# A two-layer graph block on one core: the first transposing transfers ahead of layer 1's weights, constants split by use, weight splits at other places

## The chip, the core and the metric

The kernel runs on one core of one Trainium2 chip. The metric is the device time of one execution in microseconds (us). The engines of the core are named as in the profile: PE (TensorE, matrix products), DVE (VectorE), ACT (ScalarE), POOL (GpSimd) and SP (SyncE, which here only issues transfers). SPq and ACTq are the two queues from which transfers are issued.

## What is computed

64 items of 128 rows by 384 columns, each with a 128x128 adjacency matrix. In short:

```
h = relu(layernorm(x))
for layer in 0, 1:                       # the graph layers, on h
    u = h @ h.T / sqrt(384);  a = softmax(u);  delta = a * adj
    attn = delta / (sum(delta) + 1e-10)
    ctx = (attn*upper) @ (h@Wl.T + bl) + diag(attn) * (h@Ws.T + bs) + (attn*lower) @ (h@Wr.T + br)
    h = relu(layernorm(ctx) * ln_w + ln_b)
x = x + h
h = relu(layernorm(x))
q, k, v = h@Wq+bq, h@Wk+bk, h@Wv+bv      # 12 heads of 32
scores = q@k.T / sqrt(32) + beta*adj, masked where adj is 0
out = x + softmax(scores) @ v
```

## The kernel before

The program is a software pipeline. Each engine has its own function `step(t, on)`, and `run_steps` calls it for 73 steps. In a step an engine works on up to ten items that are at different depths: `on[k]` says whether item t-k exists. The order of work within a step is written out by hand and is the same in every step, so that an engine always works its list off in order, and waits on semaphores (`wait_ge`) for the others. PE counts its own steps from the first similarity product. In the text, "item 1" is the second item, and "full steps" are those in which all depths are occupied. `[p]` picks one of two buffers by the item's parity.

The path of an item that matters here. In layer 0: `x_in[0]` is loaded (SP), `sum_junk` and `sq_junk[3]` give mean and variance (ACT), POOL makes `rstd[3]` and `h_rows[0]`, ACT rounds it to `halves[0]` HI (f16), DVE makes the LO half (`low_half`), and SP issues a transposing transfer of both halves into `hT[0]` (`transpose_halves`). PE then computes the similarity (L260) and three projections SELF, RIGHT, LEFT (L242, nine matmuls each). DVE takes `u_max`, ACT `u_nbias` and `e_rows`, DVE `delta`, PE transposes it (L316), DVE makes `deltaT` (L580), PE the context (L266, L267), DVE `ctx` (L764), `scaled` and `o_rows`, and then the same again for layer 1 with `halves[1]`, `hT[1]`, `delta[1]` (transposed at L299). After that come `x_mid`, `h_rows[1]`, `halves[2]`, `hT[2]` and the attention.

The weights need preparation. Nine matrices of 576 KB are loaded (`load_weights`, L159) into raw rooms; ACT scales and rounds each to `w_hi` (L406), DVE computes the rest `w_lo` (L564). Numbers 0 to 2 are those of layer 0, 3 to 5 those of layer 1, 6 to 8 those of the attention (Q, K, V). The constants are rows that are broadcast to 128 partitions: three biases of 192 KB (`bias3`, which ACT scales at L410), `gain` and `shift` per layer, `bv_rows`, and the small `bqk` and `beta_col`, which are written in elements of 4 bytes.

Before the change, ACT's queue loads weights 0 to 2 and then all five constants of layer 0, before ACT starts any computing. SP's queue loads two items of x, four adjacency tiles and the attention's constants; in its step 2 weights 3 to 5 and layer 1's constants; in its step 4 weights 6 to 8. The splits of three weights at a time stand behind item 0's half of layer 0 (step 2), of layer 1 (step 5) and of the attention (step 7), on ACT and on DVE.

## Time and profile before

| | |
|---|---|
| median of 3 runs | 1374.13 us (1373.51 to 1375.85) |
| profiled execution, own time | 1371.17 us |
| its span in the trace | 1369.4 us |
| PE busy | 1316.8 us, 96% of the span |
| DVE, ACT, POOL busy | 1093.3, 963.5, 385.3 us (80%, 70%, 28%) |
| transfers | 98.10 MB, 72 GB/s in the mean |

The profiled execution took 1.8 us more than its span, which lies around it, and 3.0 us less than the median of the runs. The times of all rows count from the start of the span. A row of the time order gives the start, the time taken, the engine (PEld is PE's weight load, SPq and ACTq are transfer issues), the source line, the operation, what is written and read, the number of instructions that were merged, and in brackets for how long the engine had been idle, and what ended it.

### The profile page before, as it was taken

The numbers are of one execution on the slowest core, as the hardware profiler recorded it, in microseconds if no ns is written. First come the engines' busy times: TensorE is split into PE (matmuls) and PEld (weight loads), VectorE is DVE, ScalarE is ACT, GpSimd is POOL, SyncE is SP. The second block draws the span as 40 slices with busy tenths as digits, with TensorE's granted clock in tenths as the row PEclk, the third lists the DMA queues.
The fourth block names the chain that finished last, engine by engine and source line by source line (L and its number), as shares of the span: only waits on it lengthen the run. The fifth ranks groups of instructions, "written<-read, shape, count | busy, mean of one in ns | idle before, by whom it ended". The sixth has DMA issues, their size and how long they took to land.

```text
span 1369.4 us, 38951 instructions
## 1 busy us (share of the span) xinstructions
PE 1316.8 (96%) x14080; PEld 937.9 (68%) x14080; DVE 1093.3 (80%) x4297; ACT 963.5 (70%) x3917; POOL 385.3 (28%) x907
## 2 busy tenths in 40 slices
PE   1889999999999999999999999999999999999996
PEld 1566776777777777677677677677677777777764
DVE  2778788888888888888888888878888888888874
ACT  3457677777777777777777777767777777776675
POOL 2423233223223223323313323323322322322210
PEclk9999999999999999999999999999999999999997
DMA  9232232323323223223223223222232323322210
GB/s 268 63 62 67 67 73 69 67 70 76 64 67 77 67 63 81 62 63 82 61 63 83 66 64 77 68 66 73 73 64 69 77 65 65 77 67 52 61 40 25
DMA packets 215217, 98.10 MB, mean 72 GB/s; under 512 B 161008, under 2 KB 215024, under 8 KB 215024
## 3 DMA queue, kind: packets, MB, share of 16 engines
q1 hardware_dynamic: 213104, 92.85, 28.1%
q10 hardware_dynamic: 1920, 2.75, 0.8%
q8 instruction: 112, 1.84, 0.6%
q14 instruction: 81, 0.66, 0.2%
HBM read 45.22 MB, written 12.58 MB: 42 GB/s over the span
## 4 chain that ended last, share of the span: by engine, by line
PE 93%; DVE 2%; ACT 1%; DMA 1%; SPq 1%; issue 0%; ACTq 0%; POOL 0%; POOLq 0%; DVEq 0%
PE bank L242 47%; PE bank L251 14%; PE bank L266 6%; PE bank L267 6%; PE bank L280 6%; PE bank L260 5%; PE bank L286 4%; PE bank L274 3%; PE bank L292 1%; DMA hT<-halves 1%; DVE w_lo L564 1%; PE bank L316 1%; PE bank L299 0%; DVE scores L590 0%; SPq L159 0%
## 5 line engine op out<-in xcount | busy, mean ns | idle before, releaser
L242 PE MATMUL bank<-w_hi,hT 128*128 128x384 f16 x2688 | 711.6, 328 | 0.6 <-DVE proj L664 0.6
L242 PE MATMUL bank<-w_lo,hT 128*128 128x384 f16 x1344 | 440.5, 328 | 0.0
L242 PEld LDWEIGHTS bank<-w_hi,hT 128*128 128x128 f16 x2688 | 264.0, 98 | 176.7 <-issue 16.3
L423 ACT ACTIVATE probs<-scores,s_nbias 128x128 f32<-128x128 f32 x768 | 296.2, 388 | 0.0
L251 PE MATMUL bank<-hT,w_hi 128*128 128x128 f16 x2304 | 202.1, 220 | 2.4 <-DMA hT<-halves 1.9
L590 DVE CUSTOM_DVE_ANT_0 scores<-bank,adj_bias 128x128 f32<-128x128 f32 x768 | 180.2, 283 | 23.0 <-PE bank L274 23.0
L251 PE MATMUL bank<-hT,w_lo 128*128 128x128 f16 x1152 | 198.3, 220 | 0.0
L242 PEld LDWEIGHTS bank<-w_lo,hT 128*128 128x128 f16 x1344 | 132.0, 98 | 83.0 <-issue 15.6
L251 PEld LDWEIGHTS bank<-hT,w_hi 128*128 128x128 f16 x2304 | 181.1, 99 | 3.9 <-DMA hT<-halves 3.1
L830 POOL TENSOR_SCALAR var_eps<-sq_sum,den 128x1 f32<-128x1 f32 x64 | 16.9, 264 | 564.1 <-ACT sq_junk L534 564.1
L423 ACT ACTIVATION_READ_ACCUMULATOR probs<-scores,s_nbias 128x1 f32 x768 | 144.6, 188 | 0.0
L280 PE MATMUL bank<-ident,probs 128*128 128x128 f32 x768 | 127.4, 275 | 5.1 <-ACT probs L423 4.5
L584 DVE SCALAR_TENSOR_TENSOR qT_lo<-bank,bqk,qT_hi 128x128 f16<-128x128 f32 x192 | 55.6, 345 | 92.1 <-ACT qT_hi L418 92.1
L260 PEld LDWEIGHTS bank<-hT 128*128 128x128 f16 x1152 | 75.4, 98 | 57.7 <-DMA hT<-halves 27.5
L251 PEld LDWEIGHTS bank<-hT,w_lo 128*128 128x128 f16 x1152 | 113.4, 98 | 0.0
L260 PE MATMUL bank<-hT 128*128 128x128 f16 x1152 | 85.7, 220 | 27.5 <-DMA hT<-halves 27.5
L280 PEld LDWEIGHTS bank<-ident,probs 128*128 128x128 f32 x768 | 95.7, 143 | 23.4 <-ACT probs L423 6.8
L266 PE MATMUL bank<-proj,deltaT 128*128 128x384 f32 x256 | 104.7, 491 | 4.6 <-DVE deltaT L580 4.6
L267 PE MATMUL bank<-proj,deltaT 128*128 128x384 f32 x256 | 104.2, 489 | 0.0
L418 ACT ACTIVATE qT_hi<-bank,bqk 128x128 f16<-128x128 f32 x192 | 56.5, 365 | 52.8 <-PE bank L251 52.8
L790 POOL TENSOR_SCALAR var_eps<-sq_sum 128x1 f32<-128x1 f32 x64 | 12.2, 190 | 287.5 <-ACT sq_junk L450 287.5
L534 ACT ACTIVATE sq_junk<-ctx,row_sum 128x384 bf16<-128x384 f32 x64 | 39.4, 615 | 72.7 <-DVE ctx L717 72.7
(112 smaller groups left out, 2635.5 us busy)
## 6 DMA issues: line engine op xcount, KB each, us to landing
x_in<-in_x SPq DMA_DIRECT2D x128, 192.0 KB, 2.5
adj_in<-in_adj SPq DMA_DIRECT2D x192, 64.0 KB, 2.1
out<-w_room SPq DMA_DIRECT2D x64, 192.0 KB, 2.0
hT<-halves SPq DMA_TRANSPOSE x192, 2.5
w_room<-in_L_gnn_Wl ACTq DMA_DIRECT2D x1, 576.0 KB, 4.6
w_room<-in_L_gnn_Wr ACTq DMA_DIRECT2D x1, 576.0 KB, 6.5
w_room<-in_L_gnn_Ws ACTq DMA_DIRECT2D x1, 576.0 KB, 8.0
scores<-in_L_gnn_Wl SPq DMA_DIRECT2D x1, 576.0 KB, 9.8
```

The lines of the kernel that those rows point to most:

```text
L242: last = nc.tensor.matmul(dst[:, 0:D], h[:, a, k, :], w_part[b][:, n, k, :], start=(k == 0 and (a, b) == (HI, HI)), stop=(k == KT - 1 and ...
L251: last = nc.tensor.matmul(dst[:, m * S:(m + 1) * S], w_part[a][:, n, k, m * 128:(m + 1) * 128], h[:, b, k, :], start=(k == 0 and (a, b) == ...
L260: last = nc.tensor.matmul(dst[:, 0:S], h[:, a, k, :], h[:, b, k, :], start=(k == 0 and (a, b) == (HI, HI)), stop=(k == KT - 1 and (a, b) = ...
L266: nc.tensor.matmul(dst[:, 0:D], dT[:, 0, :], prj[:, LEFT, :], start=True, stop=False)
L267: nc.tensor.matmul(dst[:, 0:D], dT[:, 1, :], prj[:, RIGHT, :], start=False, stop=True).then_inc(done, 1)
L274: last = nc.tensor.matmul(dst[r][:, k * S:(k + 1) * S], q[a][quad, k, :], k_[b][quad, k, :], start=((a, b) == (HI, HI)), stop=((a, b) == ( ...
L280: last = nc.tensor.transpose(dst[:, k * S:(k + 1) * S], probs[s][:, r, k, :], ident[:, :])
L286: last = nc.tensor.matmul(dst[r * HD:(r + 1) * HD, k * S:(k + 1) * S], v_rows[s][:, h * HD:(h + 1) * HD], probsT[s][:, r, k, :], start=Tru ...
L418: last = nc.scalar.activation(dst[HI][:, m, :], b[:, m * S:(m + 1) * S], ACT.Identity, bias=bqk[:, j, m:m + 1])
L423: last = nc.scalar.activation(probs[s][:, r, k, :], scores[s][:, r, k, :], ACT.Exp, bias=s_nbias[s][:, r, k:k + 1], scale=A_SCALE, accum_o ...
L584: last = nc.vector.scalar_tensor_tensor(dst[LO][:, m, :], b[:, m * S:(m + 1) * S], bqk[:, j, m:m + 1], dst[HI][:, m, :], ALU.add, ALU.subt ...
L590: last = nc.vector.tensor_tensor_reduce(out=scores[s][:, r, k, :], in0=b[:, k * S:(k + 1) * S], in1=adj_bias[s][:, :], scale=1.0, scalar=- ...
```

## The change

Five edits, in words:

1. SP's step 2 no longer issues weights 3 to 5 and layer 1's constants. They are issued in its step 4, behind the transposing transfer of item 1, together with two adjacency tiles and the attention's constants, which were issued in step 0 before. Weights 6, 7 and 8 are issued one by one in steps 5, 6 and 7, each behind a transposing transfer.
2. Layer 0's constants are issued from SP's queue in step 0, not from ACT's.
3. The semaphore of a layer's five constants becomes two: one for the three biases, for which ACT's scaling waits, and one for `gain` and `shift`, for which DVE's first `scaled` waits.
4. The splits of weights 3 to 5 move from item 0's half of layer 1 (step 5) to a place behind item 2's half of layer 0 (step 4). Those of weights 6, 7 and 8 move from step 7 to steps 5, 6 and 7, one each.
5. Two pairs of waits change their order (DVE's before `delta[0]`, POOL's before `var_eps[1]`).

The core of the diff:

```diff
@@ SP, step
             if is_step(t, 0):
...
                 for i in range(2):
-                    for j in (0, 2):
-                        sp.dma_start(adj_in[j][i][:, :], rows_of(adj, i)).then_inc(adj_loaded[j][i], 16)
-                load_attention_constants()
+                    sp.dma_start(adj_in[0][i][:, :], rows_of(adj, i)).then_inc(adj_loaded[0][i], 16)
+                load_biases(0)
+                load_norm_constants(0)
...
                 transpose_halves(hT[0][p[3]], halves[0][p[3]], hT_landed[0][p[3]])
+            if is_step(t, 4):
+                load_weights(sp, 3, 6)
+                for i in range(2):
+                    sp.dma_start(adj_in[2][i][:, :], rows_of(adj, i)).then_inc(adj_loaded[2][i], 16)
+                load_biases(1)
+                load_norm_constants(1)
+                load_attention_constants()
+            if is_step(t, 5):
+                load_weights(sp, 6, 7)
+            if is_step(t, 6):
+                load_weights(sp, 7, 8)
+            if is_step(t, 7):
+                load_weights(sp, 8, 9)
...
                 sp.dma_start(x_in[0][p[0]][:, :], rows_of(x, t)).then_inc(x_loaded[0][p[0]], 16)
-            if is_step(t, 2):
-                load_weights(sp, 3, 6)
-                load_graph_constants(sp, 1)
-            if is_step(t, 4):
-                load_weights(sp, 6, 9)
@@ ACT
-            act.wait_ge(graph_consts_loaded[l], 16 * N_GRAPH_CONSTS)
+            act.wait_ge(biases_loaded[l], 16 * 3)
...
-                if is_step(t, 7):
-                    split_weights(6, 9)
-                    scale_bqk()
...
+            if is_step(t, 4):
+                split_weights(3, 6)
+                scale_bias3(1)
+            if is_step(t, 5):
+                split_weights(6, 7)
+                scale_bqk()
+            if is_step(t, 6):
+                split_weights(7, 8)
+            if is_step(t, 7):
+                split_weights(8, 9)
...
-                if is_step(t, 5):
-                    split_weights(3, 6)
-                    scale_bias3(1)
...
         load_weights(act, 0, 3)
-        load_graph_constants(act, 0)
@@ DVE
-                if is_step(t, 7):
-                    split_weights(6, 9)
...
+                if is_step(t, 5):
+                    dve.wait_ge(norm_consts_loaded[0], 16 * 2)
                 dve.wait_ge(neg_mean_made[0], n[5])
...
-                if is_step(t, 5):
-                    split_weights(3, 6)
...
+            if is_step(t, 4):
+                split_weights(3, 6)
+            if is_step(t, 5):
+                split_weights(6, 7)
+            if is_step(t, 6):
+                split_weights(7, 8)
+            if is_step(t, 7):
+                split_weights(8, 9)
             if on[3]:
                 dve.wait_ge(u_done[0], n[3])
```

SP's queue at its steps 2 and 3, before. `hT0_0` is the transposed input of item 0, `x_in0_0` there the x of item 2, and the semaphore `low_made0` counts the low halves of layer 0.

```order
L217 DMA x_in0_0<-in_x 128x384 [waits h_made0]
L159 DMA scores_0<-in_L0_gnn_Wl 128x3x384
L159 DMA scores_1<-in_L0_gnn_Wr 128x3x384
L159 DMA probs_0<-in_L0_gnn_Ws 128x3x384
L166 DMA bias3<-in_L0_gnn_bl 128x384
L166 DMA bias3<-in_L0_gnn_br 128x384
L166 DMA bias3<-in_L0_gnn_bs 128x384
L168 DMA gain<-in_L0_gnn_ln_w 128x384
L168 DMA shift<-in_L0_gnn_ln_b 128x384
L183 DMA_TRANSPOSE hT0_0<-halves0_0 128x6x128 [waits low_made0]
L217 DMA x_in0_1<-in_x 128x384 [waits h_made0]
L183 DMA_TRANSPOSE hT0_1<-halves0_1 128x6x128 [waits low_made0]
```

The same place now, from the end of step 0 (layer 0's last four constants) to item 1's transposing transfer:

```order
L171 DMA bias3<-in_L0_gnn_br 128x384
L171 DMA bias3<-in_L0_gnn_bs 128x384
L175 DMA gain<-in_L0_gnn_ln_w 128x384
L175 DMA shift<-in_L0_gnn_ln_b 128x384
L232 DMA x_in0_0<-in_x 128x384 [waits h_made0]
L185 DMA_TRANSPOSE hT0_0<-halves0_0 128x6x128 [waits low_made0]
L232 DMA x_in0_1<-in_x 128x384 [waits h_made0]
L185 DMA_TRANSPOSE hT0_1<-halves0_1 128x6x128 [waits low_made0]
```

The eight transfers of layer 1 no longer stand between item 2's x and the first transposing transfer; five constants of layer 0 stand ahead of both. Next, SP's queue from item 1's transposing transfer to item 2's, before:

```order
L183 DMA_TRANSPOSE hT0_1<-halves0_1 128x6x128 [waits low_made0]
L217 DMA x_in0_0<-in_x 128x384 [waits h_made0]
L159 DMA probs_1<-in_L1_gnn_Wq 128x3x384
L159 DMA probsT_0<-in_L1_gnn_Wk 128x3x384
L159 DMA probsT_1<-in_L1_gnn_Wv 128x3x384
L226 DMA adj_in0_0<-in_adj 128x128 [waits delta_made0]
L183 DMA_TRANSPOSE hT0_0<-halves0_0 128x6x128 [waits low_made0]
```

And now, the end of that stretch; three weights, two adjacency tiles and three biases stand ahead of these rows:

```order
L175 DMA gain<-in_L0_gnn_ln_w 128x384
L175 DMA shift<-in_L0_gnn_ln_b 128x384
L178 DMA bv_rows<-in_L1_gnn_bv 128x384
L180 DMA bqk<-in_L1_gnn_bq 128x3x1
L181 DMA bqk<-in_L1_gnn_bk 128x3x1
L182 DMA beta_col<-in_L1_gnn_beta 128x1
L232 DMA x_in0_0<-in_x 128x384 [waits h_made0]
L236 DMA adj_in0_0<-in_adj 128x128 [waits delta_made0]
L185 DMA_TRANSPOSE hT0_0<-halves0_0 128x6x128 [waits low_made0]
L159 DMA probs_1<-in_L1_gnn_Wq 128x3x384
```

The x of item 4 (`x_in0_0` here) stood directly behind item 1's transposing transfer; now fourteen transfers stand between them. Last, DVE's step 5 before, in which item 0 gets its low half of layer 1 (`halves1_0`) and item 1 its `deltaT`:

```order
L658 SCALAR_TENSOR_TENSOR scaled0_0<-ctx0_0,neg_mean0_0,gain 128x384 [waits neg_mean_made0]
L675 SCALAR_TENSOR_TENSOR o_rows_0<-scaled0_0,rstd0_0,shift 128x384 [waits rstd_made0,scaled_made0]
L690 TENSOR_TENSOR proj0_1<-bank1,bias3 128x384 [waits proj_done0_0]
L568 SCALAR_TENSOR_TENSOR halves1_0<-o_rows_0,halves1_0 128x384 [waits high_made1]
L564 SCALAR_TENSOR_TENSOR w_lo<-scores_0,w_hi 128x1152 [waits w_hi_made]
L564 SCALAR_TENSOR_TENSOR w_lo<-scores_1,w_hi 128x1152 [waits w_hi_made]
L564 SCALAR_TENSOR_TENSOR w_lo<-probs_0,w_hi 128x1152 [waits w_hi_made]
L580 TENSOR_TENSOR deltaT0_1<-bank6,tri 128x256 [waits dT_done0]
```

And DVE now, from the end of step 4 on:

```order
L581 SCALAR_TENSOR_TENSOR halves0_0<-h_rows0_0,halves0_0 128x384 [waits high_made0]
L577 SCALAR_TENSOR_TENSOR w_lo<-scores_0,w_hi 128x1152 [waits w_hi_made]
L577 SCALAR_TENSOR_TENSOR w_lo<-scores_1,w_hi 128x1152 [waits w_hi_made]
L577 SCALAR_TENSOR_TENSOR w_lo<-probs_0,w_hi 128x1152 [waits w_hi_made]
L746 TENSOR_REDUCE u_max0_1<-bank4 128x1 [waits u_done0]
L785 SCALAR_TENSOR_TENSOR ctx0_0,row_sum0_0<-proj0_0,diag0_0,bank1 128x384 [waits ctx_done0]
L584 ISA delta0_1,delta_sum0_1<-e_rows0_1,adj_in0_1 128x128 [waits adj_loaded0_1,e_made0]
```

The three splits have left the place ahead of item 1's `deltaT` and stand ahead of item 1's `u_max` and item 0's `ctx`.

## Rows read from the trace of the kernel before

**Rows 1.** The page: busy times; transfers of x, 192 KB each, us to landing.
```profile
PE 1316.8 (96%) x14080; PEld 937.9 (68%) x14080; DVE 1093.3 (80%) x4297; ACT 963.5 (70%) x3917; POOL 385.3 (28%) x907
...
x_in<-in_x SPq DMA_DIRECT2D x128, 192.0 KB, 2.5
```

**Rows 2.** PE's waits from 27 to 100 us: total, times, longest.
```profile
PE bank L260 <- DMA hT<-halves: 27.5, 1, 27.5
...
PE bank L266 <- DVE deltaT L580: 4.6, 1, 4.6
PE bank L299 <- DVE delta_sum L571: 3.5, 1, 3.5
PE bank L242 <- DVE proj L664: 0.6, 1, 0.6
```

**Rows 3.** Stretches: bounds, length, busy by engine (instructions), clock, DMA, GB/s.
```profile
47.40:52.50 5.10, 5.10 (x16) 2.60 (x17) 1.44 (x6) 1.25 (x5) 0.52 (x2) 0.57 0.50 125
52.50:69.80 17.30, 17.30 (x119) 10.92 (x116) 13.63 (x40) 8.58 (x29) 8.00 (x19) 1.00 0.18 45
```

**Rows 4.** All engines in order of time, 0 to 19 us.
```profile
5.66 0.49 SPq L180 DMA_DIRECT2D beta_col<-in_L_gnn_beta  x1
...
6.59 0.52 ACT L547 ACTIVATE sum_junk<-x_in 128x384 bf16<-128x384 f32 x1
...
10.40 0.56 DVE L568 SCALAR_TENSOR_TENSOR halves<-h_rows,halves 128x384 f16<-128x384 f32 x1 [10.40 <-ACT halves L495]
...
11.37 3.90 DVE L564 SCALAR_TENSOR_TENSOR w_lo<-w_room,w_hi 128x1152 f16<-128x1152 f32 x3 [0.41 <-ACT w_hi L406]
...
17.78 1.16 ACT L410 ACTIVATE bias<-bias 128x1152 f32<-128x1152 f32 x1 [4.34 <-DMA shift<-in_L_gnn_ln_b]
...
18.43 2.70 SPq L183 DMA_TRANSPOSE hT<-halves  x1
```

**Rows 5.** Three more stretches, as in rows 3; the last number is GB/s.
```profile
2.00:9.00 7.00, 0.00 (x0) 0.00 (x0) 0.00 (x0) 3.63 (x8) 1.06 (x4) 1.00 1.02 353
9.00:17.80 8.80, 0.00 (x0) 0.00 (x0) 4.45 (x4) 3.89 (x7) 2.22 (x4) 1.00 0.95 169
...
17.80:27.50 9.70, 0.00 (x0) 0.00 (x0) 0.56 (x1) 2.77 (x6) 1.40 (x3) 1.00 1.09 308
```

**Rows 6.** Transfers issued from 0 to 50 us: queue, size, us to landing.
```profile
bv_rows<-in_L_gnn_bv SPq DMA_DIRECT2D x1, 192.0 KB, 8.0
...
beta_col<-in_L_gnn_beta SPq DMA_DIRECT2D x1, 0.5 KB, 12.4
```

**Rows 7.** DVE in order of time, 38 to 46 us.
```profile
38.33 0.29 DVE L571 CUSTOM_DVE_ANT_0 delta<-e_rows,adj_in 128x128 f32<-128x128 f32 x1
...
43.11 2.63 DVE L564 SCALAR_TENSOR_TENSOR w_lo<-scores,w_hi 128x1152 f16<-128x1152 f32 x2 [0.50 <-ACT w_hi L406]
```

**Rows 8.** The chain that ended last, in order of time: start, us, what.
```profile
47.39 1.65 PE bank L266 x2
49.04 1.28 PE bank L267 x2
50.32 2.23 PE bank L242 x9
...
74.65 3.04 PE bank L242 x9
77.90 3.64 PE bank L251 x54
...
95.65 1.46 PE bank L242 x9
97.55 3.02 PE bank L251 x54
100.90 0.65 PE bank L266 x2
```

**Rows 9.** DVE in order of time, from 68 us.
```profile
68.35 0.56 DVE L568 SCALAR_TENSOR_TENSOR halves<-h_rows,halves 128x384 f16<-128x384 f32 x1
```

More of the change, by code:

```diff
@@ L110, in graph_block_program @@
     w_loaded, w_hi_made, w_lo_made = sem("w_loaded", 9), sem("w_hi_made"), sem("w_lo_made")
-    graph_consts_loaded, att_consts_loaded = sem("graph_consts_loaded", 2), sem("att_consts_loaded")
+    biases_loaded, norm_consts_loaded, att_consts_loaded = sem("biases_loaded", 2), sem("norm_consts_loaded", 2), sem("att_consts_loaded")
     memsets_made, fills_made = sem("memsets_made"), sem("fills_made")
@@ L162, in row @@
         return a[l:l + 1, :].broadcast_to([128, D])
-    def load_graph_constants(queue, l):
-        for m, b in ((LEFT, bl), (RIGHT, br), (SELF, bs)):
-            queue.dma_start(bias3[:, l, m, :], row(b, l)).then_inc(graph_consts_loaded[l], 16)
-        for dst, src in ((gain, ln_w), (shift, ln_b)):
-            queue.dma_start(dst[:, l, :], row(src, l)).then_inc(graph_consts_loaded[l], 16)
     block = nc.Block()
@@ L174, in _, with load_biases, load_norm_constants @@
     def _(sp):
+        def load_biases(l):
+            for m, b in ((LEFT, bl), (RIGHT, br), (SELF, bs)):
+                sp.dma_start(bias3[:, l, m, :], row(b, l)).then_inc(biases_loaded[l], 16)
+        def load_norm_constants(l):
+            for dst, src in ((gain, ln_w), (shift, ln_b)):
+                sp.dma_start(dst[:, l, :], row(src, l)).then_inc(norm_consts_loaded[l], 16)
         def load_attention_constants():
@@ L233, in _ @@
             sp.wait_ge(out_stored[s], 16 * (ITEMS // 2))
-    N_GRAPH_CONSTS, N_ATT_CONSTS = 5, 4
+    N_ATT_CONSTS = 4
     @block.tensor
@@ L495, in step @@
                 nc.scalar.activation(halves[0][p[2]][:, HI, :], h_rows[0][p[2]][:, :], ACT.Relu).then_inc(high_made[0], 1)
-                if is_step(t, 2):
-                    split_weights(0, 3)
-                    scale_bias3(0)
+            if is_step(t, 2):
+                split_weights(0, 3)
+                scale_bias3(0)
+            if is_step(t, 4):
[8 more added lines that the diff above has]
+                split_weights(8, 9)
             if on[8]:
@@ L603, in step @@
             if on[4]:
+                dve.wait_ge(e_made[0], n[4])
                 dve.wait_ge(adj_loaded[0][p[4]], loads[4])
-                dve.wait_ge(e_made[0], n[4])
                 mask_delta(e_rows[0][p[4]], adj_in[0][p[4]], delta[0][p[4]], delta_sum[0][p[4]], delta_made[0])
@@ L722, in step @@
                 low_half(h_rows[0][p[2]], halves[0][p[2]], low_made[0])
-                if is_step(t, 2):
-                    split_weights(0, 3)
+            if is_step(t, 2):
+                split_weights(0, 3)
+            if is_step(t, 4):
[6 more added lines that the diff above has]
+                split_weights(8, 9)
             if on[3]:
@@ L731, in step @@
             if on[6]:
+                if is_step(t, 6):
+                    dve.wait_ge(norm_consts_loaded[1], 16 * 2)
                 dve.wait_ge(neg_mean_made[1], n[6])
@@ L827, in step @@
                 denominator(den[1][p[7]], e_sum[1][p[7]], delta_sum[1][p[7]], den_made[1], den_sq_made[1], n[7])
+                pool.wait_ge(den_sq_made[1], n[7])
                 pool.wait_ge(sq_sum_made[1], n[7])
-                pool.wait_ge(den_sq_made[1], n[7])
                 nc.gpsimd.tensor_scalar(var_eps[1][p[7]][:, :], sq_sum[1][p[7]][:, :], 1.0 / D ** 3, den[1][p[7]][:, 1:2],
```

## The prediction

> **What bounds the kernel now.** I read the page first: PE is busy for 1316.8 of 1369.4 us [rows 1]. The other 52.6 us are idle time of PE, and the list of its waits shows where the part lies that a change at the start can reach [rows 2]: 27.5 us until the first transposed input lands, 4.6 us for item 1's `deltaT`, and 3.5 + 0.6 us in DVE's step 7. Then I read stretches between and behind these stops. From 52.5 to 69.8 us PE is busy without a gap at the full clock (1.00, that is 2.4 GHz), whereas from 47.4 to 52.5, right after the 4.6 us stop, the granted clock is 0.57 in the mean, so mostly its lower level of 1.2 GHz [rows 3]. So a stop costs twice: its idle time, and the slow work behind it. Full steps are PE's work alone; nothing in the change touches that work. The change is thus worth what it does to PE's stops in the first 85 us, and all later work moves along.
>
> **Step 1: when the first transposed input lands.** Before, item 0's low half is ready at 10.96 us (10.40 + 0.56), but its transposing transfer is issued at 18.43, behind eight transfers of layer 1, and lands at 27.5 [rows 2, 4]. Now the issue follows the low half directly. The table load and the first mean start up to 2.9 us earlier too, since ACT issues five transfers less ahead of them, so the issue comes at some 8 to 9 us. But the data ahead of it remain. On SP's queue stand two x (384 KB), two adjacency tiles (128 KB), five constants (960 KB) and item 2's x (192 KB), and ACT's queue has three weights (1728 KB): 3392 KB or 3.47 MB. The engines of the transfers moved 353 GB/s from 2 to 9 us, 169 GB/s from 9 to 17.8 (broadcast constants and elements of 4 bytes), and 308 GB/s from 17.8 to 27.5 (weights, broadcasts, transposing) [rows 5]. Up to 9 us that makes 2.47 MB; the last 1.0 MB is broadcasts above all and takes 3.3 us at 308 or 5.9 at 169. I take the slow rate, as these are the same constants in the same place: item 2's x lands at 14.9, and the transposed input 1 us later (estimate), at 16.0; the bounds are 13.3 and 17. The weights' low parts, which took 3.9 us for three [rows 4], are ready at about 13, and do not bind. PE starts at 16.0 where it started at 27.5: 11.5 us earlier.
>
> The trace shows SP's queue working in order: the transposing transfer waited 9 us behind constants issued before it. The Trainium skill says why (DMA: Bandwidth & Descriptors, Queues, rings and completion order): each issuing queue has one ring per transfer engine, consumed in ring order, and an engine takes turns between rings. By that rule edit 2 works against the change, for it takes 960 KB from ACT's ring and sets them ahead of item 2's x and of the first transposing transfer. Had they stayed on ACT's ring, the transfer would have only SP's other 704 KB ahead of it, and PE would start at the weights' 13; by the rule and the new order it is the 16.0 of the sum.
>
> **Step 2: what is late next.** ACT's order is fixed. After layer 0's biases it takes item 2's mean and square, then item 1's high half; DVE's low half follows. For item 0 the whole way from mean to low half took 4.4 us (6.59 to 10.96) [rows 4], POOL's part included; here POOL's part is done, and I take 2.7. Item 1's transposing transfer is so issued at 17.6, in time for PE, and the first of the fourteen transfers of the new burst at some 18.9. Behind them on the same queue stands item 4's x, for which ACT waits (L547) before it computes item 1's `u_nbias` and `e_rows`; item 2's transposing transfer stands behind that. The burst with this x is 3204 KB, 3.28 MB. Its data begin 2 us after the issue (estimate: a lone x takes 2.5 us to land [rows 1], of which 0.5 is moving at 353 GB/s), at 20.9. At 308 GB/s that is 10.7 us: 31.6. The elements of 4 bytes come on top: `beta_col` was issued three issues of 0.5 us after `bv_rows` and took 12.4 us to land against 8.0, so 6.0 us lay between their landings [rows 4, 6], part of which was the other queue's broadcasts, which are absent here. Nothing to 6.0, then; I take 2.5. Item 4's x lands at 34.1. The bounds: 30.2 (353 GB/s, nothing for the small ones) and 40.8 (the 1.18 MB of broadcasts at 169, 3.2 us more, and 6.0).
>
> In the meantime PE has 13 us of work without it, and a stop of about 2 us, because item 0's `ctx` now stands behind three splits on DVE, which wait for weights that land at 23 to 26 us. It is then idle until item 1's `delta`, 2.4 us after the x: 36.5 (mean, `u_nbias`, `e_rows`, `delta`, some 0.6 each at most). Before, that `delta` was at 38.33 [rows 7]. So most of the 11.5 us is given back at this place: 1.8 are left.
>
> **Step 3: the first split stop goes.** Before, three splits from 43.11 on kept `deltaT` of item 1 until 47, nearly 9 us after `delta` [rows 7], and PE's context waited 4.6 us for it [rows 2]. Now they are done earlier. The way from `delta` over `scaled`, `o_rows` and the low half of layer 1 took 4.3 us before the splits came; `deltaT` follows, and the context starts at 36.2 + 4.7 = 40.9, where it started at 47.4: 6.5 us. The slow clock behind the stop cost 1.65 + 1.28 - 2 x 0.65 = 1.6 us in the context and 2.23 - 1.46 = 0.8 in the next projection [rows 8]. PE then has been working for 4 us since its own stop, about as long as before it took to be at the full clock again, so I count these 2.4 us as gained. Together 8.9 us at the end of that projection.
>
> **Step 4: the second split stop.** It cost 3.5 + 0.6 us of idle time [rows 2], 3.04 - 1.46 = 1.6 in a projection and 3.64 - 3.02 = 0.6 in Q and K [rows 8]: 6.3 us. Now each of DVE's steps 5, 6 and 7 has one split (1.3 us) instead. The one of step 6 stands ahead of layer 1's `scaled`, so the whole way to item 0's `halves[2]` is up to 1.3 us later, in a stretch where DVE is busy for 13.6 of 17.3 us [rows 3]. With the low half ending at 68.9 + 1.3 [rows 9], `delta` of layer 1 comes 0.7 us after PE wants it, and the biased SELF projection, behind it, another 1.1. The one of step 7 stands ahead of the scores' bias, for which a projection waits with no slack: 0.7. So 2.5 us stay, and 3.8 are gained. Weights 6 to 8 are each issued some 4 to 6 us ahead of their split, about what an unburdened 576 KB takes; I count no wait.
>
> **Edits at nothing.** The separate semaphore of the norm constants is long past when `scaled` comes. The two swapped pairs of waits lie on DVE and POOL, which sit idle in every full step; without that cover a wait's handling costs below 0.1 us an item, 6 us in all at most, of either sign.
>
> **The sum.** 6.5 + 2.4 + 3.8 = 12.7. On the profiled execution's 1371.2 that gives 1358.5; the median of the runs lies 3.0 above it, so 1361.5 in the median.
>
> **Rivals.**
> - *The burst is no obstacle.* Item 4's x lands before ACT asks for it (about 30.5, when the biases are scaled). Then item 1's `delta` is 4 us earlier: a gain of 17, 1357. For it: the bound of 30.2. Against: it needs the best rate seen, and broadcasts never showed it.
> - *The burst is slower.* Constants at 169 GB/s and the small elements at 6.0 us set the x at 40.8, 6.7 later: a gain of 6, 1368. For it: these constants did just that before. Also here: single splits that cost more than 2.5 us.
> - *It does nothing:* the x lands at 46, and the wait on SP's queue is only moved from the first transposing transfer to the burst: 1374. Against: 46 is past the upper bound.
> - *Slower.* One mechanism, at the same place: if `bqk`'s elements hold the queue for the 12.4 us that `beta_col` took in all, and the broadcasts are slow, the x lands at 31.6 + 3.2 + 12.4 = 47.2, PE's stop lasts 17 us, and with the slow clock after it the time is 1375. It decides from an x at 50 us, 1378. Against: most of the 12.4 was spent behind other data.
>
> **How the numbers follow.** The sum as worked out (gain 9 to 15) 0.45; no obstacle, 15 to 22, 0.18; slower burst, 3 to 9, 0.22; nothing, 0.09; slower 0.06. A measurement here tells about 0.2% (2.7 us) from no change. Faster 0.85, same 0.09, slower 0.06. The likeliest case alone spans 1359 to 1365; the range takes in most of its neighbours: 1354 to 1369.
>
> **What the profile after would show.** PE's first instruction near 16 us; its longest stop after that near 31 to 36 us, ended by item 1's `delta`, with ACT's L547 (now L561) before it released by an x transfer; no stop at `deltaT`; the stops of step 7 below 2 us together; full steps of PE unchanged. I am wrong in step 1 if PE starts before 13 or after 18, in step 2 if ACT does not wait for item 4's x, in step 4 if PE stops for over 3 us between 55 and 75, and altogether if full steps change their length.

## Result and the profile after

| | before | after |
|---|---|---|
| median | 1374.41 us (1373.51 to 1375.85, 4 runs) | 1355.63 us (1354.58 to 1358.76, 4 runs) |
| ratio after / before | | 0.9866, 95% interval 0.9847 to 0.9885 |
| profiled execution | 1371.17 us, span 1369.4 | 1358.76 us, span 1357.0 |

The change made the kernel 18.8 us faster in the median; the sum of the prediction was 12.7. The profiled execution of before was faster than all four runs in the table and that of after the slowest of its own, so the two spans differ by 12.4 us only. Two executions with a lower mean granted clock, one of before (0.848, 1553.35 us) and the profiled one of e9 (0.944, 1387.26 us), are left out of all ratios. All that follows reads where in the spans the time lies.

The page of after, busy times (answers to [rows 1]):

```profile
PE 1318.0 (97%) x14080; PEld 938.0 (69%) x14080; DVE 1093.8 (81%) x4297; ACT 964.6 (71%) x3917; POOL 386.8 (29%) x907
```

PE's waits from 0 to 100 us after (line waited for: total, times, longest; answers to [rows 2]):

```profile
PE bank L270 <- DMA hT<-halves: 15.7, 1, 15.7
PE bank L326 <- DVE delta_sum L584: 2.5, 1, 2.5
PE bank L276 <- DVE deltaT L593: 1.6, 1, 1.6
PE bank L252 <- DVE ctx L785: 1.2, 1, 1.2
PE bank L252 <- DVE s_max L603: 0.7, 1, 0.7
PE bank L252 <- DVE proj L677: 0.4, 1, 0.4
```

PE starts 11.8 us earlier (15.7 against 27.5). In place of the 4.6 us at `deltaT` stand three stops, 5.3 us together: for item 0's `ctx` (1.2), for item 1's `delta` (2.5) and still for `deltaT` (1.6). Of 4.1 us in step 7, 1.1 are left.

The chain of after in order of time (start, us, what; answers to [rows 8]):

```profile
38.34 1.65 PE bank L276 x2
39.99 1.28 PE bank L277 x2
41.27 1.90 PE bank L252 x9
...
61.18 1.62 PE bank L252 x9
...
62.91 3.03 PE bank L261 x54
...
82.85 3.01 PE bank L261 x54
```

Read it against [rows 8] line by line: the context of item 1 starts at 38.34 instead of 47.39 (9.1 us earlier), Q and K of item 0 at 62.91 instead of 77.90 (15.0), Q and K of item 1 at 82.85 instead of 97.55 (14.7). This last row is called the marker below: behind it full steps follow. From one marker to the end of the span the profiled executions of all kernels, that of e9 aside, took between 1271.7 and 1274.7 us, whatever was changed (before 1271.9 and 1273.6, after 1274.2 and 1274.5), so the marker is the better measure of what an edit does, and the medians say whether it arrives in the time. The marker itself differed by 1.9 us between two profiles of after and by 0.3 to 0.7 between those of before and of e7, so differences of markers below 2 us say nothing by themselves.

### The profile page after: what moved, and what is told of

Read it like the earlier page. It is cut to its first block, busy times and chain, and to the rows that moved or that the text cites. A ratio compares the mean times of both kernels' runs of the same rounds, so it can differ in the third digit from the quotient of the medians.

```text
span 1357.0 us, 38953 instructions
## 1 busy us (share of the span) xinstructions
PE 1318.0 (97%) x14080; PEld 938.0 (69%) x14080; DVE 1093.8 (81%) x4297; ACT 964.6 (71%) x3917; POOL 386.8 (29%) x907
## 4 chain that ended last, share of the span: by engine, by line
PE 93%; DVE 2%; DMA 2%; ACT 1%; SPq 1%; issue 0%; POOL 0%; POOLq 0%; DVEq 0%; ACTq 0%
PE bank L252 47%; PE bank L261 14%; PE bank L290 6%; PE bank L276 6%; PE bank L277 6%; PE bank L270 4%; PE bank L296 4%; PE bank L284 3%; PE bank L302 1%; DMA x_in<-in_x 1%; PE bank L326 0%; DMA hT<-halves 0%; PE bank L309 0%; DVE scores L603 0%; DMA probs<-in_L_gnn_Wq 0%
## 5 line engine op out<-in xcount | busy, mean ns | idle before, releaser
L270 PE MATMUL bank<-hT 128*128 128x128 f16 x1152 | 85.7, 220 | 15.7 <-DMA hT<-halves 15.7
```

Of the source, the lines that this page charges most:

```text
L270: last = nc.tensor.matmul(dst[:, 0:S], h[:, a, k, :], h[:, b, k, :], start=(k == 0 and (a, b) == (HI, HI)), stop=(k == KT - 1 and (a, b) = ...
```

## Experiments

Every kernel ran on a chip together with the one before. A time is a median; "marker" is the start of the first 54 products of Q and K for item 1 in the profiled execution.

| kernel | median us | ratio to before, 95% | marker us |
|---|---|---|---|
| before, profiled twice | 1374.4 | | 97.55, 97.83 |
| after | 1355.63 | 0.9847 to 0.9885 | 82.85 |
| after, again | 1357.31 | 0.9857 to 0.9884 | 80.95 |
| e1 order only | 1367.45 | 0.9934 to 0.9961 | 91.80 |
| e2 splits only | 1365.09 | 0.9916 to 0.9943 | 88.68 |
| e3 constants on ACT's queue | 1357.27 | 0.9860 to 0.9894 | 81.16 |
| e4 item 4's x first | 1356.48 | 0.9854 to 0.9881 | 82.66 |
| e5 attention's splits together | 1362.07 | 0.9891 to 0.9918 | 87.08 |
| e6 gain and shift later | 1354.49 | 0.9837 to 0.9864 | 79.42 |
| e7 reordered, twice | 1351.09, 1350.83 | 0.9810 to 0.9837, 0.9817 to 0.9844 | 76.80, 76.11 |
| e8 splits spread | 1353.56 | 0.9834 to 0.9869 | 79.49 |
| e9 high half first | 1350.95 | 0.9819 to 0.9846 | not comparable |

### e1 and e2: the two halves of the change apart

e1 has all issue orders of after, but weights 3 to 8 split at their old places:

```diff
             if on[7]:
+                if is_step(t, 7):
+                    split_weights(6, 9)
...
             if on[5]:
+                if is_step(t, 5):
+                    split_weights(3, 6)
...
-            if is_step(t, 4):
-                split_weights(3, 6)
-            if is_step(t, 5):
-                split_weights(6, 7)
-            if is_step(t, 6):
-                split_weights(7, 8)
-            if is_step(t, 7):
-                split_weights(8, 9)
```

> All issue orders of the change, the splits of weights 3 to 8 left at their old places (step 5 and step 7). My theory (each stop has its own price, read from the stage where it stands): PE starts at 15.7 us as after the change, item 4's x lands at 32 and item 1's delta comes at 33.4, but the three splits then stand ahead of deltaT again, so the context starts at about 42.5 (before 47.4, after 38.3), and the stop of step 7 is back (6 us). 5 us faster than before, so some 10 us slower than the changed kernel. Rival (the early start is worth its 11.9 us by itself): 12 us faster than before.

e2 is the kernel before with the opposite edit alone (the same lines with their signs turned) and its old issue order.

> The kernel before with the splits alone at their new places. My theory: PE starts at 27.5 us; w_lo of weights 3 to 5 ends near 40, so item 1's u_max is 4 us later and its delta comes at 41.2 instead of 38.3, but deltaT is no longer behind the splits: the context starts at 45.7 instead of 47.4; the stop of step 7 falls from 4.2 us to about 1. In all 6 to 7 us faster than before. With e1 that leaves some 3 us that only both together give. Rival (the splits were no price, only the late start was): within 2 us of before.

PE's waits of e1, then of e2, 0 to 100 us:

```profile
PE bank L270 <- DMA hT<-halves: 15.7, 1, 15.7
PE bank L326 <- DVE delta_sum L580: 5.6, 1, 5.6
PE bank L276 <- DVE deltaT L589: 4.4, 1, 4.4
PE bank L309 <- DVE delta_sum L580: 3.5, 1, 3.5
```
```profile
PE bank L260 <- DMA hT<-halves: 28.6, 1, 28.6
PE bank L242 <- DVE ctx L772: 1.2, 1, 1.2
PE bank L266 <- DVE deltaT L584: 1.2, 1, 1.2
```

The order alone brings the whole early start, but 5.6 us of it go to item 1's `delta` at once and both split stops stay: 5.8 us at the marker, where 5 were expected. The places alone bring 8.9, where 6 to 7 were expected, although PE started 1.1 us later (28.6) than in the first profile of before. So both halves bring something alone, and both rivals, 12 us for the order and nothing for the places, are refuted. Whether the halves simply add up is not shown. At the marker their sum is 14.6 us, against 14.7 for the whole change in the first pair of profiles and 16.9 in the second. In the medians, against those of before on the same chip, it is 6.4 + 8.8 = 15.2 against 18.8 and 18.1, which leaves some 3 us that only both together give, as the expectation of e2 had it. The 3.5 us stop of step 7 comes with the three splits and goes with them in both orders. In e2 the granted clock is 1.00 in the whole ramp, which is part of its 8.9.

### e3 and e6: what the start waits for

e3 gives layer 0's five constants back to ACT's queue:

```diff
@@ SP, step 0
-                load_biases(0)
-                load_norm_constants(0)
@@ ACT, ahead of the steps
         load_weights(act, 0, 3)
+        for m, b in ((LEFT, bl), (RIGHT, br), (SELF, bs)):
+            act.dma_start(bias3[:, 0, m, :], row(b, 0)).then_inc(biases_loaded[0], 16)
+        for dst, src in ((gain, ln_w), (shift, ln_b)):
+            act.dma_start(dst[:, 0, :], row(src, 0)).then_inc(norm_consts_loaded[0], 16)
```

> The changed kernel with layer 0's five constants issued from ACT's queue again. By ring order (a queue's transfers go in order, the two queues take turns) the first transposed input lands 2 us earlier, at 13.3 to 14, since 960 KB less stand ahead of it on its queue; ACT's first instruction is 2.9 us later again, w_lo is ready at 15.3, so the first projection gains nothing. Whole time within 2 us of the changed kernel, 0.5 us slower as my best guess. Rival (only the bytes in flight count, not the queue): the input lands at 15.7 or later.

e6 leaves the biases where after has them, and issues `gain` and `shift` of layer 0 in the burst of step 4:

```diff
                 load_biases(0)
-                load_norm_constants(0)
...
                 load_biases(1)
+                load_norm_constants(0)
                 load_norm_constants(1)
```

> The changed kernel with layer 0's gain and shift (384 KB) issued only behind item 1's transposing transfer. If what sets the first input's landing is the sum of bytes ahead of it on both queues at the rate seen there, it lands 1.3 (308 GB/s) to 2.3 us (169 GB/s) earlier, at 13.4 to 14.4. If something else sets it (the weights on ACT's queue, landing at 10.9), it stays at 15.7. The ramp's later stops hang on item 4's x, behind as many bytes as before, so no more than 1 us of it is left at the end.

The first wait of PE in e3, and in e6:

```profile
PE bank L268 <- DMA hT<-halves: 15.8, 1, 15.8
```
```profile
PE bank L270 <- DMA hT<-halves: 13.4, 1, 13.4
```

With the constants on the other queue the start does not move, and with 384 KB less ahead it comes 2.3 us earlier, which is what 384 KB take at 169 GB/s (2.3). Against all six profiles with the full bytes ahead, which start at 15.4 to 16.1, it is 2.0 to 2.7 us. SP's issues of e3, then of after (start, us of the issue):

```profile
9.76 0.33 SPq L230 DMA_DIRECT2D x_in<-in_x  x1
10.99 1.32 SPq L185 DMA_TRANSPOSE hT<-halves  x1
```
```profile
7.42 0.33 SPq L232 DMA_DIRECT2D x_in<-in_x  x1
8.73 2.00 SPq L185 DMA_TRANSPOSE hT<-halves  x1
```

In e3 ACT issues five transfers more before it starts computing, so item 0's halves and the transposing transfer are 2.3 us later; it then lands 4.8 us after its issue, where in after it takes 6.9. The late issue does not explain the landing alone: with the 2.5 us of a full step the transfer would have landed at 13.5, not 15.8. ACT's last constant, issued at 4.80, landed 9.6 us later, at 14.4, and SP's queue moved no data from 9 to 12.5 us, although its x was issued at 9.76. The figure is that of the expectation's rival, by which only the bytes in flight count and the input lands at 15.7 or later. e3 does not separate the two, because it changed the queue and the issue time together.

The share of the transfer engines misleads here. The stretch from 10 to 11 us in e3, in after, and in the second profile of after (the clock, the DMA share and GB/s stand last):

```profile
10.00:11.00 1.00, 0.00 (x0) 0.00 (x0) 0.56 (x1) 1.00 (x2) 0.89 (x2) 1.00 0.25 94
```
```profile
10.00:11.00 1.00, 0.00 (x0) 0.00 (x0) 1.00 (x2) 0.18 (x2) 0.00 (x0) 1.00 1.07 144
```
```profile
10.00:11.00 1.00, 0.00 (x0) 0.00 (x0) 1.00 (x2) 0.04 (x1) 0.00 (x0) 1.00 0.42 157
```

By the first profile of after one would say that its engines were full and those of e3 not. The second profile of the same kernel has a share of 0.42 at 157 GB/s, and its first input landed at 15.4 all the same. So the share does not tell which of the two is held by the backlog. Edit 2 is worth nothing by itself: the start is the same, and the median of e3 lies between those of the two runs of after. e6 shows that fewer bytes ahead help; it takes them off SP's queue and off the sum of both queues at once, so it does not decide for the queue either.

e6 kept more than was expected. No more than 1 us was to be left at the end, and its median is 2.8 us below that of after on the same chip (1354.49 for 1357.31). The burst behind item 1's transposing transfer is issued 1.6 us earlier too (17.02 for 18.58), and the context of item 1 starts at 36.69.

### e4 and e5: item 4's x, and the three splits of the attention

e4 issues item 4's x ahead of the burst:

```diff
             if is_step(t, 4):
+                sp.wait_ge(h_made[0], n[2])
+                sp.dma_start(x_in[0][p[0]][:, :], rows_of(x, t)).then_inc(x_loaded[0][p[0]], 16)
                 load_weights(sp, 3, 6)
...
-            if on[0] and t >= 2:
+            if on[0] and t >= 2 and t != 4:
```

> The changed kernel with item 4's x issued ahead of the burst of weights and constants. Theory a (item 4's x is the only wait there): item 1's delta comes at 31 instead of 33.4 and the context starts 2.4 us earlier, at 35.9; 2.5 us faster than the changed kernel. Theory b (weight 6 is late next: ACT's split of it, which stands ahead of item 0's high half of layer 1, waits for its landing at 35.7): delta comes at 31, but the high half still at 36.4 and the context at 37.9; 0.5 us faster at most. I hold b.

Its waits of PE:

```profile
PE bank L272 <- DMA hT<-halves: 17.9, 2, 15.8
PE bank L254 <- DVE ctx L787: 1.7, 1, 1.7
PE bank L278 <- DVE deltaT L595: 0.8, 1, 0.8
```

The stop for `delta` (2.5) is gone, and in its place item 2's transposed input is waited for (17.9 - 15.8 = 2.1). But the context of item 1 starts at 38.18, where it started at 38.34 and 38.28, and what sets this start is not that transfer. ACT and DVE of e4:

```profile
35.52 1.16 ACT L418 ACTIVATE w_hi<-probs 128x1152 f16<-128x1152 f32 x1 [2.50 <-DMA probs<-in_L_gnn_Wq]
```
```profile
31.36 0.29 DVE L586 CUSTOM_DVE_ANT_0 delta<-e_rows,adj_in 128x128 f32<-128x128 f32 x1 [1.34 <-ACT e_rows L447]
37.23 0.56 DVE L583 SCALAR_TENSOR_TENSOR halves<-o_rows,halves 128x384 f16<-128x384 f32 x1 [2.29 <-ACT halves L525]
```

Item 1's `delta` comes at 31.36, 2.1 us earlier. ACT then waits 2.50 us for weight 6, splits it ahead of item 0's high half of layer 1, DVE's low half waits 2.29 us for that half, and `deltaT` stands behind it, so that the context is where it was. This is the expectation's theory b, whose figures were 31, 36.4 and 37.9; the high half started at 36.69. So in after two ways lead to `deltaT` and are ready at nearly the same time, one from item 4's x and one from weight 6, and to speed up one alone gives 0.1 to 0.2 us.

e5 is after with weights 6 to 8 split together at the old place in step 7 (the lines of e1's diff that name 6 to 9), and weights 3 to 5 at the new one.

> The changed kernel with the three splits of the attention's weights (6 to 8) at their old place in step 7. Theory a (they are the whole stop of step 7, and spreading them costs little): the stop of 3.5 + 0.6 us returns with its slow clock, Q and K of item 1 start 6 us later than in the changed kernel (82.9 to 89), 6 us slower in all. Theory b (my prediction's sizes: one by one they still cost 2.5 us): 4 us slower.

```profile
PE bank L309 <- DVE delta_sum L580: 3.5, 1, 3.5
PE bank L326 <- DVE delta_sum L580: 2.6, 1, 2.6
```

In PE's waits of e5 the old stop of step 7 is back. Splitting one by one is worth 1362.07 - 1357.31 = 4.8 us against the second run of after, on the same chip. That lies between the expectation's two figures, 6 and 4; the prediction had 3.8. At the marker it is 6.1 against the second profile of after and 4.2 against the first.

### After once more

> The changed kernel once more, for a second profile and five more times beside before. The start up to the steady part should repeat to 0.3 us (first input at 15.7, context of item 1 at 38.3, Q and K of item 1 at 82.9); what is left of the time behind that point, 1274.2 us of span in its first profile and 1271.8 in that of before, hangs on the granted clock of the last 35 us, so I expect a median ratio nearer to 0.989 (the ramp's 14.7 us) than to 0.9866.

The chain of this second profile, to be set against the first one's 1.65, 1.28 and 1.90, and its waits:

```profile
38.28 0.91 PE bank L276 x2
39.20 0.65 PE bank L277 x2
39.84 1.46 PE bank L252 x9
```
```profile
PE bank L326 <- DVE delta_sum L584: 2.9, 1, 2.9
PE bank L252 <- DVE ctx L785: 1.7, 1, 1.7
PE bank L276 <- DVE deltaT L593: 0.3, 1, 0.3
```

The context starts at the same time to 0.06 us, but the same 13 instructions take 3.02 us instead of 4.83. The granted clock tells why: in the first profile it falls to 0.50 at 35.2 us and is back at 1.00 at 42.0, in the second it falls at 34.2 and is back at 37.6, ahead of the context. So in the second profile PE did most of its work between `delta` and the context at the lower level, which left only 0.3 us of stop at `deltaT`, and the context at the full one. Of the 2.4 us that the forecast counted for the clock, the first profile shows 0.3, the second 2.1. Both parts of the expectation that were to repeat failed by this: the marker came at 80.95 instead of 82.9, and the ratio of the medians was 0.9870, nearer to 0.9866 than to 0.989.

### e7, e8 and e9: what else the queue holds

e7 issues weights 3 to 5 as early as their rooms are free, at the end of SP's step 3, then in step 4 item 4's x, layer 1's biases and layer 0's `gain` and `shift`; all that is needed later stands behind weight 6:

```diff
@@ SP, step 0
-                load_norm_constants(0)
@@ SP, step
             if is_step(t, 4):
-                load_weights(sp, 3, 6)
...
+                sp.dma_start(x_in[0][p[0]][:, :], rows_of(x, t)).then_inc(x_loaded[0][p[0]], 16)
                 load_biases(1)
-                load_norm_constants(1)
-                load_attention_constants()
+                load_norm_constants(0)
             if is_step(t, 5):
                 load_weights(sp, 6, 7)
+                load_attention_constants()
...
+                load_norm_constants(1)
...
+            if is_step(t, 3):
+                load_weights(sp, 3, 6)
```

> A version of the changed kernel with another order on SP's queue: gain and shift of layer 0 later, weights 3 to 5 ahead of item 1's transposing transfer, item 4's x ahead of the constants, item 2's transposing transfer and weight 6 ahead of the attention's constants. If what held the changed kernel were the landings of item 4's x and of weight 6, item 1's delta comes at 30 instead of 33.4, now set by u_max, which stands behind DVE's splits until 29, and the context starts at 34.6 instead of 38.3: 4 us faster than the changed kernel, 5 with the clock. If the landings are only passed on to another transfer of the same burst: within 1 us of it.

> The kernel of e7_reordered once more, on the same chip as e9_halves_first. If the ramp repeats, its Q/K of item 1 starts within 1 us of 76.80 and the median lies at 1350 to 1353.

Its waits of PE (first run), and ACT at the same place:

```profile
PE bank L273 <- DMA hT<-halves: 13.1, 1, 13.1
PE bank L273 <- ACT e_rows L448: 2.0, 1, 2.0
PE bank L279 <- DVE deltaT L596: 1.1, 1, 1.1
```
```profile
35.61 0.52 ACT L564 ACTIVATE sum_junk<-x_in 128x384 bf16<-128x384 f32 x1 [4.67 <-DMA x_in<-in_x]
```

Item 1's `delta` is no longer waited for, and neither is weight 6; item 5's x, behind the attention's constants, is next. The granted clock stays at 1.00 in the whole ramp. e7 is the fastest kernel of the study, with e9 level with it, and it beats before and after: its markers lie 4.2 to 6.7 us ahead of those of after, and both times its median is some 24 us below that of before on the same chip.

e8 is e7 with item 5's x ahead of those constants, and with the splits of weights 3 and 4 on DVE set between the projections of item 0:

```diff
@@ SP, step 5
                 load_weights(sp, 6, 7)
+                sp.wait_ge(h_made[0], n[2])
+                sp.dma_start(x_in[0][p[0]][:, :], rows_of(x, t)).then_inc(x_loaded[0][p[0]], 16)
                 load_attention_constants()
...
@@ DVE
                 take_diag(delta[0][p[4]], diag_junk[0], diag[0][p[4]], diag_made[0])
+                if is_step(t, 4):
+                    split_weights(3, 4)
...
+                if is_step(t, 4):
+                    split_weights(4, 5)
...
-                split_weights(3, 6)
+                split_weights(5, 6)
```

> The reordered version (e7) with two further edits: DVE's splits of weights 3 and 4 stand one by one in its gaps between item 0's projections, only that of weight 5 ahead of u_max and ctx; and item 5's x is issued ahead of the attention's constants. In e7 ctx of item 0 (1.2 us), deltaT (1.1) and, behind item 5's late x, e_rows (2.0) stopped PE. If these stops are what the splits and the queue's order leave, they go: up to 4 us faster than e7, item 1's context at 30.3 instead of 31.9, Q and K of item 1 at 73 instead of 76.8. If the stops only move again to the next transfer or split: within 1 us of e7.

e8's wait of PE, and ACT in order of time:

```profile
PE bank L281 <- DVE deltaT L598: 3.9, 1, 3.9
```
```profile
29.22 1.16 ACT L421 ACTIVATE w_hi<-probs 128x1152 f16<-128x1152 f32 x1 [1.57 <-DMA probs<-in_L_gnn_Wq]
32.23 0.21 ACT L429 ACTIVATE bqk<-bqk 128x6 f32<-128x6 f32 x1 [1.85 <-DMA beta_col<-in_L_gnn_beta]
32.34 0.51 ACT L528 ACTIVATE halves<-o_rows 128x384 f16<-128x384 f32 x1
```

Two stops of e7 are gone and a larger one has come: ACT waits for weight 6 and for the small constants ahead of item 0's high half of layer 1, DVE's low half waits for that half, and `deltaT` stands behind it. e8 came out 2.5 us above e7 in the median (the intervals of the ratios just touch) and 2.7 to 3.4 at the marker, where up to 4 below was expected. e9 tests this reading by moving the two behind the high half:

```diff
-            if is_step(t, 5):
-                split_weights(6, 7)
-                scale_bqk()
...
                 nc.scalar.activation(halves[1][p[5]][:, HI, :], o_rows[p[5]][:, :], ACT.Relu).then_inc(high_made[1], 1)
+            if is_step(t, 5):
+                split_weights(6, 7)
+                scale_bqk()
```

> This is the kernel of e8_spread_splits with one change on ACT: in step 5 the high half of item 0 (layer 1) stands ahead of the split of weight 6 and of the scaling of bqk, not behind both. If what cost e8 its gain is that the wait for bqk's and beta_col's small elements (1.85 us) and for weight 6 (1.57) held ACT ahead of that high half (theory A), DVE's low half no longer waits 3.3 us, the stop at deltaT falls from 3.9 us to below 1, the context starts 3 us earlier (near 31), and the Q/K of item 1 starts at 74 to 76 against 79.49: 1349 to 1351 in the median. If the split parts between the projections are what costs (theory B), the stop stays above 3 us and the time at 1353 to 1355.

```profile
PE bank L275 <- DMA hT<-halves: 15.9, 2, 13.3
PE bank L281 <- DVE deltaT L598: 1.4, 2, 0.7
```

The stop at `deltaT` ahead of item 1's context falls from 3.9 to 0.7 us (the other 0.7 is ahead of item 0's), DVE's low half no longer waits, and the context starts at 30.05 instead of 33.83: theory A holds for the stop. But 15.9 - 13.3 = 2.6 us are now waited for item 2's transposed input, which SP issues at 31.97, behind x and constants. In this profile the granted clock is 0.95 also where the other profiles have 1.00, so its marker is not compared, only what waits for what. The other four executions took 1350.6 to 1354.3 us, in the median 1350.95 (1351.31 with the profiled one), which is the time of e7. Against e8 that is 2.6 us less, but the intervals of the two ratios overlap, so the gain in time is not shown.

### Before once more

> The kernel before, for a second profile. Its ramp should repeat: first input at 27.5 us, stops of 4.6 and 3.5 us, Q and K of item 1 at 97.6 to within 0.5 us except for the granted clock behind a stop, which differed by 1.9 us between two profiles of the changed kernel. The span behind that point was 1271.8 us, the shortest of all profiles so far (up to 1274.7), though no kernel changes anything there: I expect 1273 to 1275 this time.

All of it came as expected: the first input at 27.7, the same stops, the marker at 97.83, 0.3 us from the first, and 1273.6 us behind it. The median is 1374.17, the ratio 0.9990 to 1.0008.

## Why the prediction was right, step by step

**Direction and mechanism: right, the size near the edge of the range.** 1361.5 us was forecast, 1355.6 came, within 1354 to 1369 but outside the 1359 to 1365 of the likeliest case. The gain of 18.8 falls into the band from 15 to 22 that had a chance of 0.18, not into the sum's own from 9 to 15. Behind the ramp nothing changed: Q and K of a later item start at 219.67 in the trace of before and at 204.97 in that of after, still 14.7 us apart.

**Step 1, the start: right, 15.7 for 16.0.** Item 2's x was to land at 14.9 and landed there. This term rests on bytes and rates, and e6 agrees with it in amount (2.3 us for 384 KB). The two stretches of after that answer to [rows 5]:

```profile
2.00:9.00 7.00, 0.00 (x0) 0.00 (x0) 0.56 (x1) 5.31 (x12) 2.84 (x8) 1.00 1.03 344
9.00:15.60 6.60, 0.00 (x0) 0.00 (x0) 4.02 (x3) 4.10 (x7) 0.31 (x1) 1.00 1.08 218
```

What the text made of queue order failed: it said that with the constants on ACT's queue PE would start at 13, and e3 started at 15.8. It overlooked that these issues delay ACT's own first work, by 2.3 us at the transposing transfer, and that leaves another 2.3 us open, since the transfer would otherwise have landed at 13.5. Of the rule of the Trainium skill (DMA: Bandwidth & Descriptors, Queues, rings and completion order), no run here shows whether it holds: the landing at 15.8 is what the rival said, by which only the bytes count.

**Step 2, item 4's x: right in place, pessimistic in size.** ACT's wait for it is there, and DVE's behind it:

```profile
32.19 0.52 ACT L561 ACTIVATE sum_junk<-x_in 128x384 bf16<-128x384 f32 x1 [2.41 <-DMA x_in<-in_x]
...
35.69 1.16 ACT L416 ACTIVATE w_hi<-probs 128x1152 f16<-128x1152 f32 x1 [0.60 <-DMA probs<-in_L_gnn_Wq]
...
36.85 0.51 ACT L523 ACTIVATE halves<-o_rows 128x384 f16<-128x384 f32 x1
```
```profile
33.42 0.29 DVE L584 CUSTOM_DVE_ANT_0 delta<-e_rows,adj_in 128x128 f32<-128x128 f32 x1 [3.84 <-ACT e_rows L445]
...
37.39 0.56 DVE L581 SCALAR_TENSOR_TENSOR halves<-o_rows,halves 128x384 f16<-128x384 f32 x1 [0.39 <-ACT halves L523]
```

The x landed at 32.1, not 34.1, and `delta` followed in 1.3 us, not 2.4: it came at 33.4 instead of 36.5. The x came 0.5 us after the 31.6 that the bytes alone gave, so the 2.5 us for the elements of 4 bytes were probably too much; `beta_col` landed 5.7 us after its issue here, against 12.4 before [rows 6]. No run takes these elements away, so their own price is not shown.

**Step 3, the first split stop: 9.4 us for 8.9, by luck.** Two errors of the sum cancel. It took `delta` at 36.2 us (step 2 had worked out 36.5, which would have made 8.6 of the 8.9); `delta` came at 33.4, 2.8 us earlier. From there to the context 4.9 us passed, where 4.7 were counted. Of the clock's 2.4 us the first profile gave back 0.3: its clock was at 0.50 until 42.0 us, through the whole context. 8.9 + 2.8 - 0.2 - 2.1 = 9.4. In the second profile, whose clock was back ahead of the context, it is 11.2 us. PE's stop at `deltaT`, where none was forecast, is not a further loss: it lies within the 4.9 us, and was 1.6 us in one profile and 0.3 in the other.

One step of the text failed in its reasoning: "Weights 6 to 8 are each issued some 4 to 6 us ahead of their split, about what an unburdened 576 KB takes; I count no wait." Weight 6 was issued at 31.19 and asked for at 35.1, and the row at 35.69 shows ACT waiting 0.6 us for it; behind it the split's 1.2 us and the scaling stand ahead of the high half for which DVE's low half and then `deltaT` wait. In after this cost little: item 0's `o_rows` was ready at 36.53 and the high half started at 36.85, and in the second profile ACT did not wait for weight 6 at all. But it is the second way to the same point. With item 4's x out of the way ACT waited 2.50 us for weight 6 (e4), and e8 and e9 show the same place again.

**Step 4, the second split stop: undersized.** 2.5 us were left over for the single splits; the trace shows 0.7 + 0.4 and projection and Q/K back at 1.62 and 3.03. The gain at this place is 15.0 - 9.4 = 5.6 up to Q and K of item 0, and 5.3 up to the marker, where 3.8 were forecast. The supposed 0.7 us before `delta` of layer 1 does not occur as a stop of PE; the 0.7 for the scores' bias does, as forecast. By e5 the one-by-one form is worth 4.8 us in the median.

**The sum.** In the profiled pair the marker gains 14.7 against 12.7; 2.0 more, of which the smaller leftover of step 4 is 1.5 and step 3 is 0.5. The second profile of after gains 16.6 on the first of before, as its clock is back sooner, and 16.9 on the second. What is left up to the medians' 18.8, and 18.1 in the second run, is 1 to 4 us, and it is not shown where it lies: the executions without a trace may have had other clocks in the ramp or other times behind the marker.

What the time behind the marker goes with can be read, though. In all thirteen comparable profiles the last item's transposing transfer stands on the chain near the end. Where it took 2.5 to 2.6 us (six profiles), 1271.7 to 1272.8 us lay behind the marker; where it took 4.0 to 4.6 (seven), 1273.6 to 1274.7. Before has one profile of each kind (2.52 and 4.01), and so has e7 (4.22 and 2.56), so it comes without any edit. The granted clock of the last 35 us does not order them: 0.81 and 0.83 in the two of before, 0.74 and 0.80 in the two of after. Why the transfer takes longer in some executions, no run settles.

**The rivals.** "The burst is no obstacle" came nearest in the time (1357 for 1355.6), yet not in its mechanism: item 4's x is waited for, 2.4 us by ACT, and PE stops 2.5 us for the `delta` behind it. "Does nothing" and "slower" needed an x at 46 us or later; it landed at 32.1. The late order of issue that they feared is a real cost, but of a few us: e7, which removes most of it, gains 4 to 7 more at the marker.

## What to carry to other kernels

At the start of a pipeline, count the bytes that are issued ahead of the first transfer the engines need, on all queues, and send each constant only when its first reader is near; and count the issues themselves too, where an engine that computes also issues. A one-off piece of work such as a weight split costs nothing where the engine has idle time and no one waits behind it, and its full length, plus the slow clock after the stop, ahead of a link of the chain. Before counting the gain of a late transfer that is moved forward, follow every way into the instruction that waits: e4 brought item 4's x forward, removed a stop of 2.5 us and got 0.2, because weight 6 reached the same `deltaT` at nearly the same time.

## What the runs showed of the hardware

- The granted clock fell and came back at other times in two executions of one kernel (0.50 from 35.2 to 42.0 us, and from 34.2 to 37.6), though the context behind started at the same time to 0.06 us: its 13 instructions took 4.83 or 3.02 us. A forecast should carry such a term (here 2.4 us) as a span from nothing to its whole.
- The share of the transfer engines is no measure of how much they move: from 10 to 11 us it was 1.07 at 144 GB/s in one profile of after, 0.42 at 157 in the other, and 0.25 at 94 in e3; while weights were moved, from 2 to 9 us, it was 1.03 at 344 in after. The first input landed at 15.4 to 15.8 in all three.
- A transposing transfer took 6.9 us to land behind a backlog and 4.8 in e3, against 2.5 in full steps. Near the end of the program, where the transfers ran at 24 GB/s in the mean, one took 2.5 to 2.6 us in six profiles and 4.0 to 4.6 in seven.
- Five transfers issued from ACT's queue, 0.45 to 0.84 us each, delayed the transposing transfer that hangs on ACT's first work by 2.3 us.
